# Graph attention with a residual norm: two places for the first tile's probabilities, one place for v, norm sums on ScalarE, and the bias as a product

## What was changed

- `prob_first` gets two places. The mask and maximum of a first tile now wait for the transpose of the first tile two steps back, not one.
- `z` gets three places instead of two.
- `v_block` has one place. Its three parts are loaded separately, each after the mixing of that part in the unit before; a unit has 12 loads of v instead of 4, with the same bytes.
- The output bias goes into the projection's sum as one more product: a matrix of ones times a matrix whose rows 0 and 32 hold the high and the low part of the bias.
- ScalarE clips at zero while it copies out (`Relu`). It then sums z and, around the mean, its squares, in two passes with an accumulator. GpSimd's bias and clip passes and VectorE's moments are gone from the steps; GpSimd scales the sum to the mean.
- GpSimd combines the pairs of heads after the work on output tiles of the same slot, not before it. In the drain ScalarE clips, and VectorE only adds the residual and takes the moments; the high parts are split earlier.

```diff
-        v_block = sb("v_block", [P, 2, FJ, HD], F32)
+        v_block = sb("v_block", [P, FJ, HD], F32)
-        prob_first = sb("prob_first", [P, N], F32)
+        prob_first = sb("prob_first", [P, RING, N], F32)
...
-            return prob_second[:, t % RING, :] if e else prob_first[:, :]
+            return (prob_second if e else prob_first)[:, t % RING, :]
...
-                until(dve, turned, b, TILES, 2 * (t - RING) + 2 if e else 2 * (t - 1) + 1)
+                until(dve, turned, b, TILES, 2 * (t - RING) + e + 1)
...
-            def load_v(b, u, quarters):
-                until(sp, part_mixed, b, UNITS * CHUNKS, (u - 1) * CHUNKS)
-                for i in quarters:
-                    sp.dma_start(v_block[i * BLK:(i + 1) * BLK, u % 2, :, :],
-                                 v_all[one(b + u // UNITS), u % HEADS, :, :, :].rearrange("o c j d -> c (o j) d")
-                                 ).then_inc(v_in[u % 2], 16)
+            def load_v(b, u, c):
+                until(sp, part_mixed, b, UNITS * CHUNKS, (u - 1) * CHUNKS + c + 1)
+                j = slice(2 * CUTS[c], 2 * CUTS[c + 1])
+                for i in range(KB):
+                    sp.dma_start(v_block[i * BLK:(i + 1) * BLK, j, :],
+                                 v_all[one(b), u, :, j, :].rearrange("o c j d -> c (o j) d")).then_inc(v_in[c], 16)
...
-                u, e = t // T, t % T
-                if e < 2 and there(b, u, UNITS) and not (b is FIRST and u < 1):
-                    load_v(b, u, (2 * e, 2 * e + 1))
+                u, c = (t - 1) // T, (t - 1) % T
+                if c < CHUNKS and 0 <= u < UNITS and not (b == FIRST and u == 0):
+                    load_v(b, u, c)
...
+                nc.tensor.matmul(outp, ones[:, :], bias_pad[:, :], start=True, stop=False)
                 terms = [(a, c, g) for a, c in TERMS for g in range(PAIRS)]
                 for n, (a, c, g) in enumerate(terms):
                     last = nc.tensor.matmul(outp, parts[a][:, g, :], w[c][:, g, :],
-                                            start=n == 0, stop=n == len(terms) - 1)
+                                            start=False, stop=n == len(terms) - 1)
...
-                nc.gpsimd.tensor_tensor(zo, zo, bias[:, :], ALU.add).then_inc(biased, 1)
-                until(pool, biased, b, QT, o + 1)
-                nc.gpsimd.tensor_scalar(zo, zo, 0.0, 0.0, ALU.max, ALU.add).then_inc(clipped, 1)
...
+            def centre(b, o):
+                m = (b * QT + o) % Z_RING
+                until(pool, row_summed, b, QT, o + 1)
+                nc.gpsimd.tensor_scalar(z_mean[:, m:m + 1], z_sum[:, m:m + 1], -1.0 / D, None, ALU.mult
+                                        ).then_inc(centred, 1)
...
-                nc.scalar.activation(z[:, o % Z_RING, :], outp, ACT.Copy).then_inc(copied_out, 1)
+                nc.scalar.activation(z[:, m % Z_RING, :], outp, ACT.Relu).then_inc(clipped, 1)
+
+            def total(b, o):
+                m = (b * QT + o) % Z_RING
+                until(act, summed, b, QT, o + 1)
+                nc.scalar.activation(z[:, m, :], z[:, m, :], ACT.Copy, accum_out=z_sum[:, m:m + 1]
+                                     ).then_inc(row_summed, 1)
+
+            def squares(b, o):
+                m = (b * QT + o) % Z_RING
+                until(act, centred, b, QT, o + 1)
+                nc.scalar.activation(x_res[:, o % 2, :], z[:, m, :], ACT.Square, bias=z_mean[:, m:m + 1],
+                                     accum_out=z_square[:, m:m + 1]).then_inc(ready, 1)
...
-            def moments(b, o):
-                zo = z[:, o % Z_RING, :]
-                until(dve, summed, b, QT, o + 1)
-                nc.vector.bn_stats(out=stats[:, :], in_=zo).then_inc(stat_done, 1)
-                until(dve, stat_done, b, QT, o + 1)
-                nc.vector.bn_aggr(out=mean_var[:, o % Z_RING, :], in_=stats[:, :]).then_inc(ready, 1)
...
-                nc.vector.tensor_tensor(zo, of, bias[:, :], ALU.add).then_inc(end_biased, 1)
-                dve.wait_ge(end_biased, o + 1)
-                nc.vector.scalar_tensor_tensor(out=zo, in0=zo, scalar=0.0, in1=end_x[:, o, :], op0=ALU.max, op1=ALU.add
-                                               ).then_inc(end_summed, 1)
+                dve.wait_ge(end_clipped, o + 1)
+                nc.vector.tensor_tensor(zo, zo, end_x[:, o, :], ALU.add).then_inc(end_summed, 1)
```

More of the change, by code:

```diff
@@ L328, in attend @@
     RING = 2
-    Z_RING = 2
+    Z_RING = 3
     TAIL = 11
@@ L367, in attend @@
         wo_lo = sb("wo_lo", [P, PAIRS, D], F32R)
-        bias = sb("bias", [P, D], F32)
+        bias_pad = sb("bias_pad", [P, D], F32R)
+        ones = sb("ones", [P, P], F32R)
         q_part = sb("q_part", [P, 2, 2, T * P], F32R)
         k_part = sb("k_part", [P, 2, 2, N], F32R)
-        v_block = sb("v_block", [P, 2, FJ, HD], F32)
+        v_block = sb("v_block", [P, FJ, HD], F32)
         adj_in = sb("adj_in", [P, N], I32)
         mask = sb("mask", [P, 2, QT, N], U8)
-        prob_first = sb("prob_first", [P, N], F32)
+        prob_first = sb("prob_first", [P, RING, N], F32)
         prob_second = sb("prob_second", [P, RING, N], F32)
@@ L389, in attend @@
         stats = sb("stats", [P, 6], F32)
-        mean_var = sb("mean_var", [P, Z_RING, 2], F32)
+        z_sum = sb("z_sum", [P, Z_RING], F32)
+        z_mean = sb("z_mean", [P, Z_RING], F32)
+        z_square = sb("z_square", [P, Z_RING], F32)
         half_power = sb("half_power", [P, 1], F32)
@@ L412, in attend @@
         qk_in = [sem(f"qk_in{n}") for n in range(2)]
-        v_in = [sem(f"v_in{n}") for n in range(2)]
+        v_in = [sem(f"v_in{n}") for n in range(CHUNKS)]
         first_in = sem("first_in")
@@ L434, in attend @@
         projected = sem("projected")
[L435 to L436 removed]
         clipped = sem("clipped")
         summed = sem("summed")
[L439 removed]
+        row_summed = sem("row_summed")
+        centred = sem("centred")
         ready = sem("ready")
@@ L525, in load_x @@
             def load_x(b, o):
-                until(sp, summed, b, QT, o - 1)
+                until(sp, ready, b, QT, o - 1)
                 sp.dma_start(x_res[:, o % 2, :], rows_of(x, b + o // QT, o % QT)).then_inc(x_in[o % 2], 16)
@@ L539, in _ @@
                     sp.dma_start(wo_raw, wo.rearrange("(g p) n -> p g n", p=P)).then_inc(wo_in, 16)
-                    sp.dma_start(bias[:, :], bo.rearrange("(a n) -> a n", a=1).to_broadcast([P, D])).then_inc(bias_in, 16)
+                    sp.dma_start(bias_raw, bo.rearrange("(a n) -> a n", a=1).to_broadcast([P, D])).then_inc(bias_in, 16)
                 sp.wait_ge(first_in, (t + 1) * 32)
-            load_v(FIRST, 0, range(KB))
+            for c in range(CHUNKS):
+                load_v(FIRST, 0, c)
             for e in range(2):
@@ L580, in _ @@
         def _(pool):
+            nc.gpsimd.memset(bias_pad[:, :].bitcast(F32), 0.0).then_inc(consts, 1)
+            nc.gpsimd.memset(ones[:, :].bitcast(F32), 1.0).then_inc(consts, 1)
             nc.gpsimd.memset(half_power[:, :], -0.5).then_inc(consts, 1)
@@ L615, in add_x @@
             def add_x(b, o):
-                zo = z[:, o % Z_RING, :]
-                until(pool, copied_out, b, QT, o + 1)
-                if b is FIRST and o == 0:
-                    pool.wait_ge(bias_in, 16)
-                nc.gpsimd.tensor_tensor(zo, zo, bias[:, :], ALU.add).then_inc(biased, 1)
-                until(pool, biased, b, QT, o + 1)
-                nc.gpsimd.tensor_scalar(zo, zo, 0.0, 0.0, ALU.max, ALU.add).then_inc(clipped, 1)
+                zo = z[:, (b * QT + o) % Z_RING, :]
                 until(pool, clipped, b, QT, o + 1)
@@ L645, in slot @@
                     invert(b, t // T)
-                g = t // (2 * T) - 1
-                if t % (2 * T) == T + 1 and there(b, g, PAIRS) and not (b == LAST and g == PAIRS - 1):
-                    combine(b, par, g)
+                for o in outs_of(b, t, 3):
+                    centre(b, o)
                 for o in outs_of(b, t, -1):
@@ L654, in slot @@
                     finish(b, o)
+                g = t // (2 * T) - 1
+                if t % (2 * T) == T + 1 and there(b, g, PAIRS) and not (b == LAST and g == PAIRS - 1):
+                    combine(b, par, g)
                 for n in masks_of(b, t):
@@ L692, in mix @@
             def mix(b, u, c):
+                until(pe, v_in[c], b, UNITS * KB * 16, (u + 1) * KB * 16)
                 if c == 0:
-                    until(pe, v_in[u % 2], b, UNITS // 2 * KB * 16, (u // 2 + 1) * KB * 16)
                     until(pe, turned, b, TILES, (u + 1) * 2 * T)
@@ L701, in mix @@
                             cols = slice(odd * HD, (odd + 1) * HD)
-                            last = nc.tensor.matmul(mixed[cols, i, 0:QT * BLK], v_block[rows, u % 2, 2 * j + odd, :],
+                            last = nc.tensor.matmul(mixed[cols, i, 0:QT * BLK], v_block[rows, 2 * j + odd, :],
```

(71 more changed lines are left out.)

35 lines of the change are left out of this document (16 added, 19 removed).

## What the kernel has to compute

```python
# x: (16, 1024, 512), adj: (16, 1024, 1024) int32, 8 heads of 64, all float32
q = (x @ Wq + bq).reshape(bs, n, 8, 64)          # k and v alike
logits = jnp.einsum('bqhd,bkhd->bhqk', q, k) / np.sqrt(64)
logits = jnp.where((adj > 0)[:, None, :, :], logits, -1e9)
attn = jax.nn.softmax(logits, axis=-1)
out = jnp.einsum('bhqk,bkhd->bqhd', attn, v).reshape(bs, n, 512)
out = jax.nn.relu(out @ Wo + bo)
result = _layernorm(x + out, axis=-1)            # eps 1e-5, no weight and bias
```

## The kernel as it stood

| | us |
|---|---|
| median of 3 runs (lowest, highest) | 3735.67 (3732.62, 3740.89) |
| the profiled execution's own time | 3732.22 |
| its span in the profile | 3730.4 |
| busy: TensorE / VectorE / ScalarE / GpSimd | 3307.7 / 2873.4 / 1904.4 / 1683.1 |
| VectorE in the chain that ended last | 58% of the span |
| VectorE's norm statistics (L869, L871), 120 of each | 78.2 and 21.8 |
| TensorE's granted clock, mean | 0.987 of full speed |

### Its profile

The page is one execution under the profiler, slowest core; times in us unless marked ns, Lnnn a source line. Parts: engine busy times, 40 slices in busy tenths (PEclk is TensorE's granted clock), DMA queues, the critical chain, the costliest instruction groups (busy, mean ns, idle before and its releaser), DMA issues.

```text
span 3730.4 us, 107033 instructions
## 1 busy us (share of the span) xinstructions
PE 3307.7 (89%) x45056; PEld 2427.5 (65%) x45056; DVE 2873.4 (77%) x3910; ACT 1904.4 (51%) x3098; POOL 1683.1 (45%) x1493
## 2 busy tenths in 40 slices
PE   8999999999986788888888888888888888888886
PEld 6888888888864566666666655666666666666665
DVE  3333333333328999999999999999999999999996
ACT  2222122212215566666666666666666666666663
POOL 0000000000002266676676676676676676666655
PEclk9999999999988999999999999999999999999998
DMA  6656556556558788878878878878878878888772
GB/s 199 204 181 197 181 178 207 178 179 194 184 172 192 178 192 202 204 193 205 207 190 204 207 189 202 203 190 202 207 191 205 205 196 202 203 199 204 184 182 89
DMA packets 385349, 716.45 MB, mean 192 GB/s; under 512 B 177792, under 2 KB 177792, under 8 KB 352128
## 3 DMA queue, kind: packets, MB, share of 16 engines
q1 hardware_dynamic: 384896, 710.06, 73.4%
HBM read 508.04 MB, written 201.85 MB: 190 GB/s over the span
## 4 chain that ended last, share of the span: by engine, by line
DVE 58%; issue 6%; PE 5%; DMA 1%; POOL 1%; ACT 0%; SPq 0%; DVEq 0%; POOLq 0%
DVE prob_t L856 26%; DVE prob_first L846 15%; DVE prob_second L846 14%; PE score L686 2%; PE mixed L702 2%; DVE stats L869 2%; DMA prob_t<-in_adj_dram 1%; PE mixed L717 0%; DVE neg_max L846 0%; PE score L743 0%; DMA k_part<-qk_all 0%; DVE inv_t L864 0%; DVEq L36 0%; DVE mean_var L871 0%; POOL z L622 0%
## 5 line engine op out<-in xcount | busy, mean ns | idle before, releaser
L686 PE MATMUL score<-k_part,q_part 64*128 64x512 f32 x6144 | 864.1, 413 | 351.3 <-DVE neg_max L846 323.3
L702 PE MATMUL mixed<-prob_t,v_block 32*64 32x256 f32 x32768 | 1012.0, 380 | 28.7 <-issue 27.8
L768 ACT ACTIVATE prob_first<-prob_first,neg_max 128x1024 f32<-128x1024 f32 x512 | 588.5, 1149 | 846.5 <-DVE neg_max L846 839.6
L686 PEld LDWEIGHTS score<-k_part,q_part 64*128 64x128 f32 x6144 | 560.1, 187 | 657.1 <-DVE neg_max L846 447.6
L702 PEld LDWEIGHTS mixed<-prob_t,v_block 32*64 32x64 f32 x32768 | 718.9, 131 | 288.4 <-issue 187.3
L846 DVE CUSTOM_DVE_ANT_0 prob_first<-score,mask 128x1024 f32<-128x1024 f32 x512 | 627.0, 1225 | 60.9 <-PE score L686 16.9
L856 DVE STREAM_TRANSPOSE prob_t<-prob_second 128x1024 f32<-128x1024 f32 x512 | 635.0, 1240 | 0.0
L846 DVE CUSTOM_DVE_ANT_0 prob_second<-score,mask 128x1024 f32<-128x1024 f32 x512 | 624.3, 1219 | 0.0
L856 DVE STREAM_TRANSPOSE prob_t<-prob_first 128x1024 f32<-128x1024 f32 x512 | 616.1, 1203 | 1.7 <-PE mixed L702 1.7
L224 ACT ACTIVATE out_qk<-bank,bias_qk 128x512 fp32r<-128x512 f32 x256 | 175.8, 688 | 808.1 <-PE bank L184 799.8
L768 ACT ACTIVATE prob_second<-prob_second,neg_max 128x1024 f32<-128x1024 f32 x512 | 587.0, 1146 | 1.6
(11 more groups left out here) (67 smaller groups left out, 3801.8 us busy)
## 6 DMA issues: line engine op xcount, KB each, us to landing
qk_all<-out_qk SPq DMA_DIRECT2D x256, 512.0 KB, 2.8
k_part<-qk_all SPq DMA_DIRECT2D x256, 512.0 KB, 7.1
v_block<-v_all SPq DMA_DIRECT2D x512, 256.0 KB, 9.0
q_part<-qk_all SPq DMA_DIRECT2D x256, 256.0 KB, 5.3
adj_in<-in_adj_dram SPq DMA_DIRECT2D x120, 512.0 KB, 6.6
x_raw<-in_x_t_dram SPq DMA_DIRECT2D x32, 1024.0 KB, 7.2
v_all<-out_v SPq DMA_DIRECT2D x512, 64.0 KB, 1.7
inv_b<-inv_all SPq DMA_DIRECT2D x128, 256.0 KB, 5.6
```

The source lines that it names most:

```text
L686: last = nc.tensor.matmul(score[e][:, cols], q_part[rows, u % 2, a, s * P:(s + 1) * P], k_part[rows, u % 2, c, cols], start=n == 0, stop=n ...
L702: last = nc.tensor.matmul(mixed[cols, i, 0:QT * BLK], v_block[rows, u % 2, 2 * j + odd, :], prob_t[rows, u % 2, 2 * j + odd, :, :, :] .rea ...
L768: nc.scalar.activation(prob(t, e), prob(t, e), ACT.Exp, bias=neg_max[:, t % RING, e:e + 1], scale=-1.0, accum_out=row_sum[:, u % 2, n:n + ...
```

## Expected

The prediction took VectorE to bound the attention stage, busy 974.97 us of 1,000. Terms: 3735.7 - 156 (steps) - 8 (drain) + 15 (taken back) = about 3587 us, range 3560 to 3650.

## Measured

The edit saved 2.8% of the run time.

| | before | after |
|---|---|---|
| median (lowest, highest), us | 3734.14 (3729.85, 3740.89), 4 runs | 3629.74 (3622.60, 3644.27), 4 runs |
| profiled execution: span, us | 3730.4 | 3623.7 |
| first to last step (starts of the first tile's mask and maximum) | 2548.2 | 2451.8 |
| from the last step's start to the end | 68.7 | 58.2 |
| busy: TensorE / VectorE / ScalarE / GpSimd | 3307.7 / 2873.4 / 1904.4 / 1683.1 | 3339.9 / 2740.3 / 2067.6 / 1286.2 |

The ratio is 0.972 with a 95% interval of 0.9704 to 0.9737: 104 us, or 2.8%, faster. The forecast was 3587 us.

What follows compares the result with a forecast made beforehand.

Steps and rivals of the forecast that it cites:

- the undisturbed steps: Attention-stage steps: 1.26 us saved per unit of four, about 161 over 128 units, less 5 without statistics: 156 us.
- The bound: Attention stage: VectorE is the bound, busy 974.97 us of 1,000, against 874.13 for TensorE and 653.14 for ScalarE.
- its last step: Attention stage: starts near 1,125 us; the last of 512 steps ends near 3,648, about 4.93 us a step.
- The wait on its own transpose: VectorE's first-tile mask-and-max waits for the transpose emptying the one buffer; with two places 0.19 us should go.
- The statistics: Norm statistics leave VectorE's steps: the transpose-to-mask stretch with them is 1.94 us; that step saves 0.78.
- The step with the inverses' transpose: VectorE's step with the small transpose of the inverses: expected to save 0.10 us.
- The drain: Drain loses bias and clip on GpSimd and one pass of eight on VectorE: about 8 us saved.
- What comes back: Attention stage: TensorE's narrow slack passes some hiccups and late scores on to VectorE; 15 us taken back.
- some hiccups and late scores: TensorE disturbances that its narrow slack, at some 95% of a step, passes to VectorE; covered by the 15 us.
- The strongest way to the other side: Single v place and busy transfer engines delay every unit's mixing: 1.5 us each, 192 us, giving 3779; slower: chance 0.04.

## Afterwards

### Why the forecast had the direction right and the gain too large

The measured outcome has one main cause: VectorE set the pace of the attention stage, and two things were taken off it, the wait of the first tile's mask on the transpose just ahead, and the norm's statistics. With both given back, and all else of the change left in, the kernel took 3719.8 us, where the changed one takes 3629.7 and the kernel before 3735.5. So 90 of the 106 us between the last two are these two savings; the other 16 come with the rest of the change, 7.5 of them seen in the drain. In what follows a unit is one head of one batch, four steps; the undisturbed step is the length that a quarter of the steps at a place of the unit stay under, and the surplus is all time of the 511 intervals above it. The gain was smaller than forecast because the savings used up TensorE's slack: its stops for instructions that come late, and with them late scores, now reach VectorE. Of 192 us saved in the undisturbed steps 96 came back as surplus (20.5 us before, 116.5 after); with v loaded for the first unit alone the surplus was 22.2.

That 3629.7 lies only 43 us from the forecast 3587 is partly luck: the savings were 38 us larger than forecast and hid that much of a loss that was 81 us larger.

Point by point:

- **The bound.** The forecast took VectorE, busy 975 us of 1,000, as the bound. Right (only its last step is misread: it starts at 3,662 us, and doesn't end near 3,648, which changes nothing in the sum): undisturbed steps went from 4.80, 4.80, 4.80 and 5.39 us to 4.55, 4.64, 4.54 and 4.55.
- **The wait on its own transpose**, forecast as 0.19 us a step, measured as 0.25. The forecast took the distance of two unblocked transposes, 1.16 us; the mask in fact begins 1.12 us after the transpose, and the operation behind it gains some hundredths as well. The Trainium skill, "VectorE: DVE Perf Modes", section "The DRAIN you can't avoid", reports that in a row of eight copies a semaphore after each costs nothing extra; these traces differ for a transpose and the mask behind it: with one place, and so with the wait on the transpose just ahead, the step is 4.80 us, without it 4.55.
- **The statistics**, forecast as 0.78 us in one step of four together with that wait, measured as 0.84 (5.39 to 4.55). The step with the inverses' transpose saved 0.16, not 0.10. In all the undisturbed steps gave 192 us, forecast 156. The drain gave 10.5, forecast 8.
- **What comes back** is the term that was mis-sized: 15 us forecast, 96 measured. The forecast saw TensorE at about 95% of a step (it was busy 921 us of 1,000) and expected "some hiccups and late scores", but put no price on them from rows. The row was there: TensorE of the kernel before stopped 30 times for 27 us in the mixing with nothing to wait for, and waited 262 us for VectorE, so the stops did not show. With shorter steps the wait is 89 us and the stops are 46 for 51 us, and they reach VectorE: it waits 44 us for scores that are late, where it was 6.
- **What the stops are.** TensorE runs out of instructions: every stop of over 0.4 us inside a mixing begins at the end of a block of 256 instructions, and ends about 1.4 us after a 16 KB transfer on the instruction queue. With v loaded for the first unit alone (all others mix that same v again), 0.65 of the transfer engines' time instead of 0.86, no stop was left at the same work of TensorE, and the kernel took 3531.0 us with steps that kept the undisturbed length. So the 96 us hang on the transfers of v. Blocks end inside a mixing as often in that run (232 times, 224 in the changed kernel), so it isn't their place. The 16 KB transfer itself is not slowed, 1.26 us against 1.22 with v loaded once; it starts late, 2.4 us after TensorE began the block ahead against 0.9. That run also takes v's loads out of the one queue through which all loads are issued, so it doesn't separate busy transfer engines from what is queued at the wrong moment. A part of the 96 us is the clock: behind six of the longest stops TensorE's granted clock was halved, at most 10 us by their length. The Trainium skill, "Runtime: NRT & Kernel Launch", section "Instruction fetch mechanics", says that an engine's instructions come in blocks of 16 KiB, 256 instructions, over a transfer queue of its own. The trace agrees, with transfers of 16,384 bytes and stops at the 256th instruction. It also says that the cost is mostly hidden; here it is not, with 51 us.
- **The part that the forecast did not see**: the residual rows are late. It took two things. GpSimd's bias and clip, 3.2 us, no longer lie ahead of the addition, so x could be used 3.6 us after the start of the step that copies the tile out, instead of 6.8; and x, which stands in one queue behind loads of v that now wait for a mixing, lands at 6.5 us instead of 1.2. By these medians either alone would have left x in time, the second barely; no run tried that. The changed kernel waits for x 98 times, and the mean, ScalarE's sums and the exponentials come late behind it (VectorE waits 23 us for the exponential, TensorE 28 us for ScalarE's copies). But taking this away alone gave nothing: with the residual loaded two slots earlier these waits were gone, and the kernel took 3635.3 us, no change. Its trace has more stops (81 us for 51), but it is of one of its slower executions, 3643.5 us against 3625.8 for the changed kernel's trace.
- **The two savings overlap in what they bring.** With the one place for the first tile alone put back the kernel took 3667.9 us, 38 more; with the statistics alone put back 3645.5, 16 more; with both, 90 more. The first of the two, whichever it is, takes 75 to 86 us off the undisturbed steps, and the second 107 to 118, but the second brings mostly surplus (22 us with both back, 42 and 29 with one, 117 with none). With only the statistics put back VectorE is still busy 995 us of 1,000; with neither it is 962, and the bound is no longer VectorE alone.
- **The strongest way to the other side**, the mixing waiting for the single place of v, did not come: TensorE's waits in the changed kernel have no row for v. The price of the single place and its twelve small loads is indirect. With v in two places again, loaded in four large transfers (and the low part of the output weights left out to make room, at the same number of products), the kernel took 3599.9 us, 30 less, with the residual in time but for 11 waits and the surplus at 95 us. Which of the two, place or size of the loads, gives the 30 us was not tried.

Left open: whether the stops really grew when the residual came earlier, and what in the transfers makes the instructions' transfer start late, since with v in two places the engines were the busiest of all (0.90), the stops as many as ever (67), and yet the time shorter. Whether the changed kernel would stop less with its blocks' ends moved elsewhere was not tried.

### What to carry to other kernels

When the bound engine is near 100% busy, price a saving on it by what the next engine's slack will swallow: before the change list the stops and waits that this slack hides (here 30 stops of TensorE beside 262 us of waiting), for they show as soon as the slack is gone, and two savings that share one slack don't add. A pass that is taken off a helper engine moves its next need of data forward, and loads that are made to wait in a shared queue move the landing of those behind them back; here it took both to make x late, so compare the two times. And two buffers pay even inside one engine: an operation that waits on the one just ahead loses the overlap with it, 0.25 us each time here.

### What the runs showed of the hardware that was not expected

- TensorE runs through 192 instructions of a mixing in 2.85 us. With the transfer engines 0.86 busy it stops there 46 times, for 0.2 to 2.5 us; the stops of over 0.4 us are all at the end of a block of 256 instructions and end about 1.4 us after a 16 KB transfer has landed. With the engines 0.65 busy there is none. The transfer is as long in both (1.26 and 1.22 us) and starts 2.4 and 0.9 us after the block ahead was begun.
- Behind a stop or wait of TensorE of 1.8 to 3.1 us the granted clock fell to half in six cases (20.5 us in all); behind one of them 44 products took the 2.85 us in which 96 are done at full clock.
- VectorE starts the mask and maximum about 0.08 us before the transpose ahead of it has ended when it need not wait for it, and 0.15 us after its end when it must.
